# Attention part of a macaron block: bias of gates and values added on VectorE, output projection in split fp32r, sums one round later, other order of loads

**Trace summary.** The page is one execution under the profiler, slowest core; times in us unless marked ns, Lnnn a source line. Parts: engine busy times, 40 slices in busy tenths (PEclk is TensorE's granted clock), DMA queues, the critical chain, the costliest instruction groups (busy, mean ns, idle before and its releaser), DMA issues. The chain is left out here.

```text
span 2398.1 us, 37926 instructions
## 1 busy us (share of the span) xinstructions
PE 2250.6 (94%) x13564; PEld 1951.5 (81%) x13564; DVE 1652.5 (69%) x3584; ACT 908.1 (38%) x1704; POOL 872.7 (36%) x920
## 2 busy tenths in 40 slices
PE   6998999999999699976999999977998999999998
PEld 5887888888888477754889999976887888888887
DVE  5775777777776566656766666645775777777775
ACT  5222333333333566641323333425222333333332
POOL 4201233323332677731514444434201323333332
PEclk9998999999999799986989999998998999999999
DMA  5003354444543411012414444444013444544452
GB/s 179 27 27 120 110 134 130 116 133 127 132 112 73 148 34 36 32 57 65 88 40 84 85 85 83 83 61 153 27 36 119 118 131 128 133 112 141 124 134 45
DMA packets 154107, 228.04 MB, mean 95 GB/s; under 512 B 33344, under 2 KB 104512, under 8 KB 153920
## 3 DMA queue, kind: packets, MB, share of 16 engines
q1 hardware_dynamic: 102368, 157.16, 20.9%
q0 software_dynamic: 39936, 55.93, 13.5%
q10 hardware_dynamic: 11616, 12.53, 1.6%
HBM read 171.16 MB, written 54.39 MB: 94 GB/s over the span
## 5 line engine op out<-in xcount | busy, mean ns | idle before, releaser
L1184 ACT ACTIVATE me_act_f<-me_in,me_bias 128x512 f32<-128x512 f32 (+1 forms) x192 | 119.3, 621 | 296.4 <-PE me_in L142 293.0
L1184 ACT ACTIVATE f2e_silu<-f2e_in,f2e_bias 128x512 f32<-128x512 f32 (+1 forms) x136 | 90.3, 664 | 340.2 <-PE f2e_in L142 292.6
L1184 ACT ACTIVATE f1e_silu<-f1e_in,f1e_bias 128x512 f32<-128x512 f32 (+1 forms) x136 | 90.3, 664 | 339.8 <-PE f1e_in L142 291.7
L140 PE MATMUL f1e_in<-f1e_xt_hi,f1e_w_hi 128*128 128x512 f32 (+1 forms) x544 | 208.6, 383 | 3.8 <-DVE f1e_xt_lo L1252 2.3
L140 PE MATMUL f2e_in<-f2e_xt_hi,f2e_w_hi 128*128 128x512 f32 (+1 forms) x544 | 208.3, 383 | 4.1 <-DVE f2e_xt_lo L1252 2.3
L142 PE MATMUL f1e_in<-f1e_xt_hi,f1e_w_lo 128*128 128x512 f32 (+1 forms) x544 | 207.8, 382 | 0.0
L142 PE MATMUL f2e_in<-f2e_xt_hi,f2e_w_lo 128*128 128x512 f32 (+1 forms) x544 | 207.7, 382 | 0.0
L141 PE MATMUL f1e_in<-f1e_xt_lo,f1e_w_hi 128*128 128x512 f32 (+1 forms) x544 | 207.4, 381 | 0.0
L141 PE MATMUL f2e_in<-f2e_xt_lo,f2e_w_hi 128*128 128x512 f32 (+1 forms) x544 | 207.1, 381 | 0.0
L140 PE MATMUL me_down<-me_w_hi,me_act_hi 128*128 128x256 f32 x640 | 183.7, 287 | 0.0
L141 PE MATMUL me_down<-me_w_lo,me_act_hi 128*128 128x256 f32 x640 | 179.8, 281 | 0.0
(11 more groups left out here) (453 smaller groups left out, 6981.7 us busy)
## 6 DMA issues: line engine op xcount, KB each, us to landing
f_raw<-in_ffn_w SPq DMA_DIRECT2D x256, 384.0 KB, 3.8
m_raw<-in_moe_w SPq DMA_DIRECT2D x64, 256.0 KB, 2.9
f1s_x_all<-in_x SPq DMA_DIRECT2D x8, 512.0 KB, 8.1
after_ffn<-f1s_out SPq DMA_DIRECT2D x8, 512.0 KB, 2.9
after_moe<-ma_x_all SPq DMA_DIRECT2D x32, 128.0 KB, 1.7
m_h<-ma_h SPq DMA_DIRECT2D x32, 128.0 KB, 1.7
f2s_x_all<-after_moe SPq DMA_DIRECT2D x8, 512.0 KB, 8.3
out<-f2s_out SPq DMA_DIRECT2D x8, 512.0 KB, 2.9
```

The costliest lines, as they stand in the source:

```text
L140: pe.matmul(out, lh, rh, start=first, stop=False, skip_group_check=True)
L1184: act.activation(dst[:, st % 2, 0:n], ps_in[st % 2][0][:, 0:n], func, bias=bias[:, b, f:f + 1]).then_inc(silu_done, 1)
```

**Starting point.**

| what | value |
| --- | --- |
| time, median of 3 runs | 2399.43 us (2396.47 to 2401.53) |
| the profiled execution | 2399.88 us, span 2398.1 us |
| TensorE, weight loads | 2250.6 us busy (94%), 1951.5 us (81%) |
| VectorE, ScalarE, GpSimd | 1652.5 us (69%), 908.1 us (38%), 872.7 us (36%) |
| mean granted TensorE clock | 0.961 |

**Reference program.**

```python
x = x + 0.5 * ffn(layernorm(x))        # N = 4096 rows of D = 256
x = x + attn_moe(layernorm(x))         # the part that the change touches
x = x + 0.5 * ffn(layernorm(x))

def attention(x, Wq, bq, Wk, bk, Wv, bv, Wg, bg, Wo, bo):   # x = rmsnorm(layernorm(x)) * norm1_scale
    q = phi(apply_rope(heads(x @ Wq + bq)))      # 16 heads of 16, phi = elu + 1
    k = phi(apply_rope(heads(x @ Wk + bk)))
    v = heads(x @ Wv + bv)
    g = heads(sigmoid(x @ Wg + bg))
    def step(carry, inp):                        # chunks of 64 rows, in order
        S, Z = carry
        S = S + einsum('bhtd,bhte->bhde', kc, vc)
        Z = Z + kc.sum(axis=2)
        num = einsum('bhtd,bhde->bhte', qc, S)
        den = einsum('bhtd,bhd->bht', qc, Z)[..., None] + 1e-6
        return (S, Z), gc * (num / den)
    return out @ Wo + bo
# then x + attention(...), rmsnorm, router, experts (moe)
```

**Modification.** The bias of gates and values leaves TensorE: VectorE adds it as it takes both out of PSUM, in a new step at the end of its list, and ScalarE's tanh reads the gates from SBUF, at the end of its list. The output projection uses high and low fp32r parts of o and of wo (three matmuls for each half of the contraction instead of one f32 matmul), with the low part of o made by VectorE. On TensorE the projection goes behind the numerators instead of ahead of them. VectorE adds the projection to the residual with lag 7 instead of 6. At the start SyncE's queue takes the small loads, five behind the first tiles of x and four behind the last; the low weight parts are made after VectorE's first round, the bias rows are rounded (only those of q and k) ahead of ScalarE's third round, the router is scaled in VectorE's round of tile 4, and the zeros for the spare rows are stored later. The diff, complete:

```diff
--- before.py
+++ after.py
@@ -1424,7 +1424,8 @@
         w_raw = s.sb("w_raw", [P, K, 4 * D])
         w_hi, w_lo = s.sb("w_hi", [P, K, 4 * D], F32R), s.sb("w_lo", [P, K, 4 * D], F32R)
         wo, scale = s.sb("wo", [P, K, D]), s.sb("scale", [P, K])
-        bias, bias_rows = s.sb("bias", [P, 4 * D]), s.sb("bias_rows", [P, 4 * D], F32R)
+        wo_hi, wo_lo = s.sb("wo_hi", [P, K, D], F32R), s.sb("wo_lo", [P, K, D], F32R)
+        bias, bias_rows = s.sb("bias", [P, 4 * D]), s.sb("bias_rows", [P, 2 * D], F32R)
         pick_f, pick = s.sb("pick_f", [P, P]), s.sb("pick", [P, P], F32R)
         bo, rope = s.sb("bo", [P, D]), s.sb("rope", [P, Q, 4, DK // 2])
         zeros, square = s.sb("zeros", [P, K * HW]), s.sb("square", [P, D])
@@ -1439,12 +1440,12 @@
         at_hi, at_lo = s.sb("at_hi", [P, 2, K * P], F32R), s.sb("at_lo", [P, 2, K * P], F32R)
         qk, rot_a, rot_b, rot, er, pos_part, phi = (
             s.sb(n, [P, 2, 2 * D]) for n in ("qk", "rot_a", "rot_b", "rot", "er", "pos_part", "phi"))
-        tanh = s.sb("tanh", [P, KEPT, D])
+        tanh, g = s.sb("tanh", [P, KEPT, D]), s.sb("g", [P, 2, D])
         v1 = s.sb("v1", [P, 2, 2, HW])
         qt = s.sb("qt", [P, 2, K, P])
         state = s.sb("state", [P, 2, 2, 2, HW])
         den, div, o = s.sb("den", [P, HEADS]), s.sb("div", [P, D]), s.sb("o", [P, 2, D])
-        ot = s.sb("ot", [P, 2, K, P])
+        ot_hi, ot_lo = s.sb("ot_hi", [P, 2, K * P], F32R), s.sb("ot_lo", [P, 2, K * P], F32R)
         ps_ah, ps_qs = s.ps("ps_ah", (P, 2, K * P)), s.ps("ps_qs", (P, K * P + MOE_E))
         ps_a, ps_h = ps_ah[:, 0], ps_ah[:, 1]
         ps_qt, ps_score = ps_qs[:, 0:K * P].rearrange("p (k c) -> p k c", k=K), ps_qs[:, K * P:]
@@ -1452,6 +1453,8 @@
         ps_state = [s.ps(f"state{u}", (P, 2, HW)) for u in range(2)]
         ps_num, ps_o = s.ps("ps_num", (P, 2, HW)), s.ps("ps_o", (P, 2, D))
         const_in, w_hi_done, w_lo_done, set_up = (s.sem(n) for n in ("const_in", "w_hi_done", "w_lo_done", "set_up"))
+        late_in, tanh_done = s.sem("late_in"), s.sem("tanh_done")
+        ot_hi_done, wo_hi_done, wo_lo_done = s.sem("ot_hi_done"), s.sem("wo_hi_done"), s.sem("wo_lo_done")
         w_in, scale_in, bias_in = [s.sem(f"w_in{k}") for k in range(K)], s.sem("scale_in"), s.sem("bias_in")
         rows_rounded, bias_done, pick_done = s.sem("rows_rounded"), s.sem("bias_done"), s.sem("pick_done")
         x_in_s = [[s.sem(f"x_in{i}{u}") for u in range(2)] for i in range(len(LOADS))]
@@ -1471,7 +1474,7 @@
                                "spare_out"))
         h_out = [s.sem(f"h_out{u}") for u in range(H_RING)]
         block = s.enter_context(nc.Block(no_gpsimd_drain=True))
-        N_CONST = 9
+        N_CONST, N_LATE = 5, 4
 
         def tile(r):
             return r // 2 + r % 2 * Q
@@ -1483,11 +1486,11 @@
             i = next(i for i, (q0, q1) in enumerate(LOADS) if q0 <= r // 2 < q1)
             return x_in_s[i][r % 2]
 
-        def rounds(steps, after_first=None):
+        def rounds(steps, after=None):
 
             for n in range(T + max(lag for lag, _ in steps)):
-                if n == 1 and after_first:
-                    after_first()
+                if after and n == after[0]:
+                    after[1]()
                 for lag, step in steps:
                     if 0 <= n - lag < T:
                         step(n - lag)
@@ -1495,10 +1498,24 @@
         @block.sync
         def _(sp):
             last.wait(sp)
-            for i, (q0, q1) in enumerate(LOADS):
+
+            def load(i):
+                q0, q1 = LOADS[i]
                 for u in range(2):
                     sp.dma_start(x_all[:, u * Q + q0:u * Q + q1], rows_of(x_in, u * Q + q0, q1 - q0)
                                  ).then_inc(x_in_s[i][u], 16)
+
+            load(0)
+            for dst, src in ((ident[:], consts[:, C_IDENT:C_IDENT + P]),
+                             (rope[:].rearrange("p q c j -> p q (c j)"), w["rope"]),
+                             (bo[:], w["bo"].to_broadcast([P, D])),
+                             (mask[:], consts[:, C_MASK:C_MASK + HW]), (wo[:], w["wo"])):
+                sp.dma_start(dst, src).then_inc(const_in, 16)
+            for i in range(1, len(LOADS)):
+                load(i)
+            for dst, src in ((norm2[:], w["norm2"]), (router_raw[:], w["router"]), (cst[:], consts),
+                             (rb[:], w["router_b"].to_broadcast([P, MOE_E]))):
+                sp.dma_start(dst, src).then_inc(late_in, 16)
             def store_total(r):
                 sp.wait_ge(total_done, r + 1)
                 sp.dma_start(rows_of(acc, tile(r)), x_all[:, tile(r):tile(r) + 1]).then_inc(stored, 16)
@@ -1603,10 +1620,9 @@
                 ins.then_inc(a_turned, 1)
 
             def project(r, ps, cols, done):
-                pe.matmul(ps[:], pick[:], bias_rows[:, cols], start=True, stop=False, skip_group_check=True)
                 for k in range(K):
                     ins = product(pe, ps[:], [x[:, r % 2, k * P:(k + 1) * P] for x in (at_hi, at_lo)],
-                                  [x[:, k, cols] for x in (w_hi, w_lo)], False, k == K - 1)
+                                  [x[:, k, cols] for x in (w_hi, w_lo)], k == 0 and cols is VG, k == K - 1)
                 ins.then_inc(done, 1)
 
             def project_qk(r):
@@ -1617,6 +1633,7 @@
                 pe.wait_ge(at_done, r + 1)
                 if r >= 1:
                     pe.wait_ge(rot_a_done, r)
+                pe.matmul(ps_qk[:], pick[:], bias_rows[:], start=True, stop=False, skip_group_check=True)
                 project(r, ps_qk, QK, qk_done)
 
             def project_vg(r):
@@ -1672,12 +1689,15 @@
 
             def project_o(r):
                 pe.wait_ge(ot_done, r + 1)
+                if r == 0:
+                    pe.wait_ge(wo_lo_done, 1)
                 for k in range(K):
-                    ins = pe.matmul(ps_o[:, 1, :], ot[:, r % 2, k, :], wo[:, k, :], start=(k == 0), stop=(k == K - 1))
+                    ins = product(pe, ps_o[:, 1, :], [x[:, r % 2, k * P:(k + 1) * P] for x in (ot_hi, ot_lo)],
+                                  [x[:, k, :] for x in (wo_hi, wo_lo)], k == 0, k == K - 1)
                 ins.then_inc(wo_done, 1)
 
             rounds([(11, score), (5, chunk0), (3, project_qk), (6, turn_o), (10, turn_h), (2, turn_a), (5, chunk1),
-                    (3, project_vg), (6, project_o), (5, numerators)])
+                    (3, project_vg), (5, numerators), (6, project_o)])
 
         @block.scalar
         def _(act):
@@ -1685,22 +1705,14 @@
             for k in range(K):
                 act.dma_start(w_raw[:, k], w["qkvg"][:, k]).then_inc(w_in[k], 16)
             act.dma_start(bias[:], w["qkvg_b"].to_broadcast([P, 4 * D])).then_inc(bias_in, 16)
-            for dst, src in ((ident[:], consts[:, C_IDENT:C_IDENT + P]),
-                             (rope[:].rearrange("p q c j -> p q (c j)"), w["rope"]),
-                             (bo[:], w["bo"].to_broadcast([P, D])),
-                             (mask[:], consts[:, C_MASK:C_MASK + HW]), (wo[:], w["wo"]),
-                             (norm2[:], w["norm2"]), (router_raw[:], w["router"]), (cst[:], consts),
-                             (rb[:], w["router_b"].to_broadcast([P, MOE_E]))):
-                act.dma_start(dst, src).then_inc(const_in, 16)
-            act.wait_ge(set_up, 1)
-            act.dma_start(spare.rearrange("(t p) d -> p t d", p=P),
-                          zeros[:, 0:D].unsqueeze(1).to_broadcast([P, MOE_CAP // P, D])).then_inc(spare_out, 16)
             act.wait_ge(scale_in, 16)
             for k in range(K):
                 act.wait_ge(w_in[k], 16)
                 act.activation(w_hi[:, k], w_raw[:, k], ACT.Copy, scale=scale[:, k:k + 1]).then_inc(w_hi_done, 1)
-            act.wait_ge(bias_in, 16)
-            act.copy(bias_rows[:], bias[:]).then_inc(rows_rounded, 1)
+
+            def round_bias():
+                act.wait_ge(bias_in, 16)
+                act.copy(bias_rows[:], bias[:, QK]).then_inc(rows_rounded, 1)
 
             def norm(r):
                 u = r % 2
@@ -1725,15 +1737,10 @@
 
             def values(r):
                 u = r % 2
-                act.wait_ge(vg_done, r + 1)
+                act.wait_ge(v1_done, r + 1)
                 if r >= KEPT:
                     act.wait_ge(o_done, r - KEPT + 1)
-                if r >= 2:
-                    act.wait_ge(s1_done, r - 1)
-                else:
-                    act.wait_ge(set_up, 1)
-                act.activation(tanh[:, r % KEPT], ps_vg[:, D:2 * D], ACT.Tanh, scale=0.5)
-                act.copy(v1[:, u, :, 0:P], ps_vg[:, 0:D].rearrange("p (k c) -> p k c", k=2)).then_inc(v1_done, 1)
+                act.activation(tanh[:, r % KEPT], g[:, u], ACT.Tanh, scale=0.5).then_inc(tanh_done, 1)
 
             def exp_rot(r):
                 u = r % 2
@@ -1753,7 +1760,10 @@
                 act.wait_ge(o_turned, r + 1)
                 if r >= 2:
```

(45 more changed lines are left out.)

**Effect.** The kernel needs nearly the same time, 0.49% less.

| | before | after |
| --- | --- | --- |
| time, median of 7 runs | 2399.43 us (2396.47 to 2404.11) | 2387.82 us (2385.59 to 2391.12) |
| ratio | | 0.9951 (95%: 0.9941 to 0.9960) |
| span of the profiled execution | 2398.1 us | 2385.7 us |
| TensorE, VectorE, ScalarE busy | 2250.6, 1652.5, 908.1 us | 2240.5, 1681.0, 900.8 us |

What follows compares the result with a forecast made beforehand. The prediction took TensorE to set the pace in the steady attention rounds. It summed 10 us from the rounds (12.5 us cut for little slack) and 4 us at the start: 2399 - 14 = 2385 us, range 2376 to 2398 us.

Steps and rivals of the forecast that it cites:

- The sum for a round: Steady attention rounds, TensorE: projection from about 0.87 to 0.71 us, bias matmul frees about 0.23 us, together 0.39 us a round.
- VectorE's limit: Steady attention rounds: VectorE's three new 256-column operations, 1.3 us a round, against 1.9 us of idle time.
- the deduction for it: Steady rounds: 10 us taken instead of 12.5 us, as little slack would be left on VectorE and GpSimd.
- the 12.5 us: Attention rounds: 0.39 us of TensorE time saved a round, counted over 32 rounds.
- The idle time before one operation: VectorE before adding the output projection to the residual: idle 13.4 us in seven rounds, 1.9 us a round.
- The path by which the time could have ended on the slower side: In-order VectorE paces rounds 0.5 us longer: 16 us lost against 4 us won, 2411 us; slower given 0.09.
- a possible loss in the drain: End of the attention stage: the sum added one round later costs under 0.5 us.
- The start: Start of the attention stage: statistics first, small loads behind first x tiles, bias rounded later; about 4 us earlier.
- the path that was named: Start of the attention stage: the normalisation waits only for ScalarE's high weight parts, about 4 us earlier.
- 10 + 4 us: Attention stage: 10 us from the rounds plus 4 us from the start, 14 us off 2399 us.

**Why the time fell, and where the forecast was right and wrong.**

**Main cause.** Four parts of the attention stage are told apart here: the start (from its first load to its first q and k projection), the fill (to the fourth of these), the 28 rounds (to the last) and the drain (to the last router logits). In the steady rounds TensorE sets the pace, and the change takes 0.40 us of TensorE's work out of each round: 7.93 us before, 7.53 us after, 11.0 us over the 28 rounds from the fourth q and k projection to the last (24 full rounds of 0.40 us and, ahead of them, four without router work of 0.35 us). The two parts of that were each undone alone. With the bias of gates and values again a matmul on TensorE the round was 7.76 us, 0.23 us more, and the stage 7.0 us longer, although VectorE had less to do. With the output projection again in plain f32 the round was 7.70 us, 0.17 us more, and the stage 3.9 us longer. 0.23 and 0.17 are the 0.40 us.

**The sum for a round was right.** The forecast took 0.23 us for the bias matmul and 0.16 us for the projection (0.87 to 0.71 us) from the distances between weight loads, not from the durations of matmuls. Measured: the six loads of the split projection take 0.70 us. The durations would have misled: one bias matmul lasts 0.50 us in the rows of the kernel before, 896 to 956 us, but frees 0.23 us, as matmuls overlap:

```profile
L1606 PE MATMUL ma_ps_vg<-ma_bias_rows,ma_pick 128*128 128x512 f32 x8 | 4.0, 505 | 0.0
```

The Trainium skill, page "FP8 and Floating Point Precision", section "TensorE Precision Notes", says that true fp32 takes four passes through the array. The trace agrees: two plain f32 matmuls show as four weight loads 0.22 us apart, each nearly twice the 0.12 us of an fp32r product of the same width, so the eight passes of the two matmuls stand against six products of the split.

**VectorE's limit was right, but the deduction for it was wrong.** The forecast said that three more operations, 1.3 us a round, fit into VectorE's idle time, and then took only 10 us of the 12.5 us because little slack would be left. The full rounds gave 0.40 us each with nothing held back, and VectorE still waited 1.6 us a round (12.6 us in eight rounds); with two more operations of its kind in every round the round stayed at 7.53 us. The idle time before one operation, from which the slack was read (1.9 us), was not all of it: over 60 us VectorE was busy 36.3 us before, which leaves 3.1 us a round, and 46.5 us after. What the 12.5 us had too much was another thing: it counted 32 rounds, and only 28 are paced by TensorE throughout, which gives 11.0 us. The path by which the time could have ended on the slower side, VectorE's in-order list becoming the pace, did not happen in the steady rounds. It did show at both ends when the order was undone: with the projection ahead of the numerators and its sum in the same round the steady round stayed at 7.53 us, but the stage was 9.5 us longer, since TensorE waited up to 1.33 us for the low part of o in early rounds, and in the drain its clock fell to the lower level 10.8 instead of 20.4 us behind the last q and k bias matmul. The forecast had costed this part of the change only as a possible loss in the drain; beside VectorE's new work it is worth the 9.5 us. Of order and lag, which matters more is open.

**The start was right in size, but not by the path that was named.** About 4 us were forecast, because the first normalisation would wait only for ScalarE's rounding of the high weight parts; the first projection comes 3.63 us sooner after the first load. In the trace the normalisation waits 3.28 us for GpSimd's shift, well after those parts are done (789.25 us), and the first projection then waits 1.69 us for VectorE's low part of the q and k bias rows, which the change had put late; that operation starts only at 795.32 us and takes 0.69 us. With loads and preparation alone put back as they were the stage was 3.7 us longer, and all other parts of it were the same within about 0.1 us.

**The fill was missed.** The forecast had no term for the first rounds, which became 1.7 us longer. TensorE, with less to do, waits 1.24 us there for the first features (0.43 us before), and then from 808.1 to 811.4 us its granted clock is 0.50, which is 1.2 GHz. Matmuls of 512 columns start 0.43 us apart in that stretch and 0.23 us apart at 2.4 GHz, so 3.3 us of it cost about 1.6 us, an estimate from the granted clock, and that is about what the fill grew by. The traces agree: in the four kernels whose clock fell there (the changed one, and those with plain f32 projection, start put back or more work on VectorE) the fill took 18.9 to 19.4 us, in the four where it did not 17.0 to 17.5 us. What makes the clock fall is shown only in part. With the bias matmul back the wait was 0.44 us, and with ten matmuls put into the idle time there was none; the clock stayed up in both. But with projection and numerators in the old order TensorE waited 1.22 us at the same place, the clock stayed up all the same, and the fill took 17.02 us. So the wait alone does not decide it, and what does is open. The Trainium skill, page "TensorE: Matmul & The Clock Gate", section "Wait — 56ns, not 53.3ns?", gives start-to-start distances of 426.7 ns for 512 columns at 1.2 GHz and 215.7 ns at 2.4 GHz. Here it is 0.43 us at the lower level, as stated, and 0.23 us at the upper, somewhat more than stated; the estimates here use the measured one.

**The drain was missed in sign.** A loss of under 0.5 us was forecast for the sum one round later; the drain became 1.4 us shorter. Cheaper last projections are not the reason: with the projection back in plain f32 the drain is shorter still, 26.2 us, and with the split projection kept and the bias of gates and values back on TensorE it is 28.5 us, as before the change. What goes with its length in the traces is when the clock falls, counted from the last q and k bias matmul: 17.8 us before the change, 20.4 us after, 18.5 us with the bias back, 22.7 us with the plain projection, and 10.8 us with the order undone, where the drain takes 34.2 us. Counting what follows the fall as half, an estimate, the drain holds 23.1 us before, 23.7 us after and 22.5 us with the order undone. So without the clock the change would have made it longer by about the loss that was forecast, and the clock alone accounts for what the old order costs there. In the drain TensorE does wait 0.67 us for the later sum and 0.70 us for the low part of o. No run moved the clock's fall by itself, so this remains an explanation from the traces.

**From the stage to the whole.** Start -3.6, fill +1.7, rounds -11.0 and drain -1.4 make the stage 14.3 us shorter; undone one by one, the start, the bias and the projection make it 3.7 + 7.0 + 3.9 = 14.6 us longer. That these agree is partly chance, as the parts do not simply add: the order undone alone costs another 9.5 us, and the bias back on TensorE changes fill and drain too. The medians differ by 11.6 us, and the interval of the ratio reaches 14.2 us. All that lies outside the attention stage, which no experiment touched, took between 2112.7 and 2121.0 us in the eight profiled executions, 2115.4 us before and 2117.4 us after. The difference between 14.3 and 11.6 us is within that spread; nothing shows a gain given back later. The forecast of 2385 us was 2.8 us below the measured 2387.8 us and inside its range, partly by luck: in the stage 10 + 4 us were forecast and 14.3 us came, but 28 paced rounds instead of 32, a deduction for VectorE that was not needed, a fill that it left out and a drain of the other sign cancelled.

**What to carry to other kernels.**

Where one in-order engine has no idle time in a steady round, a change is worth the issue slots that it frees on that engine (the distance between starts, not the durations) times the rounds, and work moved to an engine with idle time cost nothing there. Look at fill and drain by themselves: there the round's pace setter waits for the others, its clock can fall, work added to VectorE (0.83 us a round) cost 2.7 us although it was free in the steady rounds, and an order of steps that is neutral in the steady round was worth 9.5 us here. A small gain in one stage is best checked by the length of that stage in the trace, as the rest of a long program can vary by more than the gain.

**What the runs showed of the hardware that was not expected.**

A wait of 1.24 us of TensorE was followed, 1.7 us after its end, by 3.3 us at the lower clock level, and filling it with ten matmuls of no use kept the clock up and made the fill 1.4 us shorter; yet in the kernel with the old order a wait of 1.22 us at the same place was followed by no fall. In the drain the fall lasted until the end of the stage, and the later it came, the shorter the drain (from 34.2 us with the fall at 10.8 us to 26.2 us with it at 22.7 us). VectorE's 256-column operations out of PSUM, 0.41 to 0.43 us long, could be added two at a time to a round of 7.53 us without any change in its length, though the stage's ends grew by 2.7 us.
